# State space: the skip term as a TensorE product with a diagonal, delta times input formed on VectorE

### What does this kernel compute?

```
h = layernorm(x) * (1 + ca) + sa
dbc = h @ W_in.T;  delta_lr, Bm, Cm = split(dbc, [64, 80])
delta = softplus(delta_lr @ W_dt.T + b_dt)
# scan over the sequence, for each channel and each of 16 states:
state = exp(delta * A) * state_before + delta * Bm * h
y = sum over states(state * Cm) + h * D          # h * D is the skip term
x = x + ga * y
```

### What does the change do?

The skip term no longer has a tile of its own: once, before the batches, VectorE forms four diagonal matrices of D, and TensorE multiplies the input tile with them into the PSUM sum, a plain matrix product where a product with the identity in transposing form stood. The product of delta and input moves from GpSimd's stream, after units 30, 32, 34 and 36, to VectorE's, after units 28, 30, 32 and 34; for the first batch it comes after the four `add_soft`.

```diff
-    skip_out = m.sb("skip_out", [P, 2, SEQ])
+    skip_diag = m.sb("skip_diag", [P, KT, P])
...
-        def u_of(f, par, j):
-            pool.wait_ge(s["delta_done"], f * KT + j + 1)
-            at_least(pool, s["misc_full"], f * PIECES)
-            nc.gpsimd.tensor_tensor(u[:, j], delta[:, par, j], gated_h[:, par, j], ALU.mult).then_inc(s["u_done"], 1)
...
-                if more and i in (30, 32, 34, 36):
-                    u_of(b + 1, 1 - par, (i - 30) // 2)
...
-                at_least(act, s["skip_done"], (f - 1) * KT)
+                at_least(act, s["skip_summed"], (f - 1) * KT)
...
+        for j in range(KT):
+            nc.vector.tensor_scalar(skip_diag[:, j], ident[:], skip[:, j:j + 1], None, ALU.mult).then_inc(s["const_set"], 1)
...
+        def u_of(f, par, j):
+            dve.wait_ge(s["delta_done"], f * KT + j + 1)
+            at_least(dve, s["misc_full"], f * PIECES)
+            nc.vector.tensor_tensor(u[:, j], delta[:, par, j], gated_h[:, par, j], ALU.mult).then_inc(s["u_done"], 1)
...
-        def skip_of(b, par, j):
-            at_least(dve, s["skip_summed"], b * KT + j - 1)
-            nc.vector.tensor_scalar(skip_out[:, j % 2], gated_h[:, par, j], skip[:, j:j + 1], None,
-                                    ALU.mult).then_inc(s["skip_done"], 1)
...
-                if i in (10, 11, 18, 19):
-                    skip_of(b, par, (10, 11, 18, 19).index(i))
...
+                    if i in (28, 30, 32, 34):
+                        u_of(b + 1, 1 - par, (i - 28) // 2)
...
-        def sum_skip(b, j):
-            pe.wait_ge(s["skip_done"], b * KT + j + 1)
+        def sum_skip(b, par, j):
             for t in range(TT):
-                last = nc.tensor.matmul(y_ps[t][:, j * P:(j + 1) * P], skip_out[:, j % 2, t * P:(t + 1) * P], ident[:],
-                                        start=False, stop=False, is_transpose=True, skip_group_check=True)
+                last = nc.tensor.matmul(y_ps[t][:, j * P:(j + 1) * P], gated_h[:, par, j, t * P:(t + 1) * P], skip_diag[:, j],
+                                        start=False, stop=False, skip_group_check=True)
...
-                if i in (13, 14, 21, 22):
-                    sum_skip(b, (13, 14, 21, 22).index(i))
+                if i in (14, 15, 21, 23):
+                    sum_skip(b, par, (14, 15, 21, 23).index(i))
```

More of the change, by code:

```diff
@@ L227, in state_space @@
         "scaled_done", "c_stored", "c_in0", "c_in1", "c_in2", "c_in3", "diag_done", "decay_done", "drive_full", "scan_done", "out_done",
-        "skip_done", "skip_summed", "summed", "x_added")}
+        "skip_summed", "summed", "x_added")}
     block = m.ctx.enter_context(nc.Block())
@@ L235, in state_space @@
     CONSTS = 6
-    NCONST = 4
+    NCONST = 4 + KT
     SCALED = [n for n in range(NSTATE) if n % 3]
@@ L354, in step @@
                 diag_of(0, 0, 1)
-                for j in range(KT):
-                    u_of(0, 0, j)
                 rstd_of(1)
@@ L544, in step @@
                     add_soft(0, 0, j)
+                for j in range(KT):
+                    u_of(0, 0, j)
                 for t in range(TT):
```

### Where does the old version spend its time?

The page is one execution under the profiler, slowest core; times in us unless marked ns, Lnnn a source line. Parts: engine busy times, 40 slices in busy tenths (PEclk is TensorE's granted clock), DMA queues, the critical chain, the costliest instruction groups (busy, mean ns, idle before and its releaser), DMA issues. The chain is left out here.

```text
span 3197.0 us, 58697 instructions
## 1 busy us (share of the span) xinstructions
PE 2687.2 (84%) x18432; PEld 2178.5 (68%) x18433; DVE 2074.6 (65%) x3411; ACT 1634.1 (51%) x4177; POOL 1580.7 (49%) x1459
## 2 busy tenths in 40 slices
PE   6388888888886924999989999599999999289988
PEld 1277777777774723777767777388888888268866
DVE  2389898889884565888878887344444444334455
ACT  0488788777863312888878888511111111023322
POOL 0289999899995622555555555211222221270053
PEclk9599999999997956999999999799999999599989
DMA  3212221222124321111111110411222221475477
GB/s 160 63 51 80 87 67 54 81 84 70 44 64 135 115 72 63 51 41 60 48 49 48 57 45 25 131 42 48 76 77 76 76 67 47 179 211 164 163 234 233
DMA packets 139015, 282.92 MB, mean 88 GB/s; under 512 B 19490, under 2 KB 21026, under 8 KB 137572
## 3 DMA queue, kind: packets, MB, share of 16 engines
q1 hardware_dynamic: 126484, 238.56, 22.2%
q0 software_dynamic: 12256, 40.90, 4.1%
HBM read 188.77 MB, written 90.64 MB: 87 GB/s over the span
## 5 line engine op out<-in xcount | busy, mean ns | idle before, releaser
L345 POOL TENSOR_TENSOR state_out<-state,c_row 128x512 f32<-128x512 f32 x512 | 656.3, 1315 | 69.0 <-DVE state L516 49.8
L516 DVE TENSOR_TENSOR_SCAN state<-decay,drive_ps 128x512 f32<-128x512 f32 x512 | 599.3, 1203 | 89.4 <-PE drive_ps L643 65.2
L1339 POOL TENSOR_TENSOR a_prob<-a_prob,a_inv 128x512 f32<-128x512 f32 x256 | 291.6, 1139 | 298.3 <-DVE a_inv L1536 298.3
L1412 ACT ACTIVATE a_prob<-a_prob,a_top 128x128 f32<-128x128 f32 x1024 | 397.1, 394 | 69.1 <-DVE a_top L1522 68.1
L430 ACT ACTIVATE decay<-delta,a_neg 128x512 f32<-128x512 f32 x512 | 355.4, 715 | 79.9 <-DVE state L516 79.4
L654 PE MATMUL y_ps<-ssm_ident,state_out 128*128 128x128 f32 x2048 | 319.2, 283 | 50.1 <-POOL state_out L345 39.7
L654 PEld LDWEIGHTS y_ps<-ssm_ident,state_out 128*128 128x128 f32 x2048 | 238.0, 144 | 109.7 <-POOL state_out L345 89.0
L424 ACT ACTIVATE u_times_b<-delta_xT,bT 128x512 f32<-128x512 f32 x320 | 228.2, 713 | 5.8 <-PE drive_ps L645 5.8
L2007 ACT CAST f_a_hi<-f_turned 128x512 fp32r<-128x512 f32 x64 | 34.5, 589 | 379.6 <-PE f_turned L2227 379.6
L645 PE MATMUL drive_ps<-ssm_ident,u_times_b 128*128 128x128 f32 x1280 | 203.2, 285 | 24.5 <-ACT u_times_b L424 13.3
L643 PE MATMUL drive_ps<-diag_b,delta_xT 128*128 128x128 f32 x1536 | 206.4, 278 | 6.7 <-issue 3.7
(11 more groups left out here) (341 smaller groups left out, 6733.7 us busy)
## 6 DMA issues: line engine op xcount, KB each, us to landing
c_row<-scratch_c_rows SPq DMA_DIRECT2D x128, 256.0 KB, 3.1
m_x<-scratch_sorted_h SPq DMA_DIRECT2D x72, 256.0 KB, 2.6
scratch_sorted_y<-m_y SPq DMA_DIRECT2D x72, 256.0 KB, 2.1
wmod_sb<-in_L_wmod SPq DMA_DIRECT2D x2, 6144.0 KB, 24.9
x_in<-in_x_rows SPq DMA_DIRECT2D x8, 1024.0 KB, 6.0
x_res<-in_x_rows SPq DMA_DIRECT2D x8, 1024.0 KB, 6.5
scratch_x<-x_res SPq DMA_DIRECT2D x8, 1024.0 KB, 5.5
b_x<-scratch_x SPq DMA_DIRECT2D x8, 1024.0 KB, 7.0
```

What stands on the lines that cost most here:

```text
L345: nc.gpsimd.tensor_tensor(out_n[:, i % RING], state[:, i % RING], c_row[:, n % 4], ALU.mult).then_inc(s["out_done"], 1)
L516: nc.vector.tensor_tensor_scan(state[:, slot], decay[:, slot], drive_ps[bank_of(i)][:], 0.0, ALU.mult, ALU.add).then_inc(s["scan_done"], 1)
L1339: nc.gpsimd.tensor_tensor(prob[:, i], prob[:, i], inv[:, i].rearrange("p (a k) -> p a k", k=1).broadcast_to([P, 4, P]), ALU.mult).then_inc ...
L1412: last = nc.scalar.activation(prob[:, i, k], prob[:, i, k], ACT.Exp, scale=-1.0, bias=top[:, i, k:k + 1], accum_out=sums[:, i, k:k + 1])
```

### How long did it take before?

| what | value |
|---|---|
| time, median of 3 runs | 3206.96 us (3205.64 to 3210.55) |
| the profiled execution, its own time | 3199.12 us |
| span of the profiled execution | 3197.0 us |
| mean granted TensorE clock | 0.922 of full speed |
| busy over the whole span: TensorE | 2687.2 us (84%) |
| VectorE | 2074.6 us (65%) |
| ScalarE | 1634.1 us (51%) |
| GpSimd | 1580.7 us (49%) |
| busy in the 90 us from 360 to 450 us, inside the state-space block: TensorE | 78.15 us |
| VectorE | 81.52 us |
| ScalarE | 75.37 us |
| GpSimd | 82.60 us |

### What was predicted before the run?

GpSimd was taken to bound most of a batch, TensorE the units with projections, VectorE next. 2.5 us in each of seven batches, 17.5 us, less about 1 us lost in the first: 16.5 us less, 3190 us, range 3170 to 3210.

### Faster or slower?

The kernel needs nearly the same time, 0.39% less.

The changed kernel takes 3194.91 us (median of 6 runs, 3189.88 to 3198.76), the kernel before 3206.52 us beside it (6 runs, 3203.87 to 3210.55). The ratio is 0.9961, 95% interval 0.9948 to 0.9974: 11.6 us less, where 16.5 us less was predicted. The profiled execution took 3189.88 us with a span of 3187.9 us at a mean granted clock of 0.925; it is the fastest of the six. The profiled execution of the kernel before, 3199.12 us, is shorter than any of its six timed runs, so the traces are compared by stretches of the state-space block and not by their whole length.

What follows compares the result with a forecast made beforehand.

Steps and rivals of the forecast that it cites:

- GpSimd sets the pace through most of a batch: State-space block: GpSimd ran almost without a gap from 402.92 us to before 477.68 us; in the units before, TensorE is last.
- Of 5.6 us of GpSimd's work, 2.5 us a batch arrive: Four products of 1.40 us leave GpSimd; VectorE becomes the next limit, so 2.5 us arrive in each of seven batches.
- VectorE comes out 0.8 us lighter: Per batch, VectorE loses four skip multiplications, 4.9 us, and takes four products priced at 1.03 us each, 4.1 us.
- The skip products cost TensorE 0.9 us a batch, partly hidden: 16 plain skip products a batch: weight loads go from 141 towards 195 ns, 0.9 us, partly hidden.
- The first batch loses about 1 us: In the first batch the products of delta and input wait for all four `add_soft`, losing about 1 us.
- The strongest way to a slower kernel: VectorE sets the pace, its products double to 8.2 us: 3.3 us more in seven batches, about 3230 us; slower: 0.13.

### Why the forecast of 16.5 us less was near, and where its steps missed

**The main cause.** The kernel became faster because the product of delta and input left GpSimd. With that move alone it took 3191.3 us against 3206.1 us, ratio 0.9958 (0.9945 to 0.9972), the whole of the measured 11.6 us; with the skip term changed alone it took 3205.0 us, ratio 0.9999 (0.9990 to 1.0008).

**GpSimd sets the pace through most of a batch: held.** That was read from a stretch of 74 us in which GpSimd hardly paused. In that part of a batch, behind the projections, the time fell by 1.5 us, from 61.0 to 59.5 us, when the product moved, alone or with the rest of the change.

**Of 5.6 us of GpSimd's work, 2.5 us a batch arrive: too high.** The 2.5 us were a judgement and not added up from rows. In the traces the seven stretches from one `add_y` (VectorE's adding of a batch's sum to x) to the next are together 11.1 us shorter with the whole change, 1.6 us each: 0.5 to 2.2 us in the first five and 2.6 us in each of the last two. VectorE takes the rest back and becomes the limit, as the forecast said. In the part behind the projections it was idle for 4.7 of 61.0 us before and for 0.9 of 59.5 us after: 3.8 us of its idle time went, and 2.3 us of work came, since the four products lie in its own stream, 0.67 us each. With the product left out on every engine the kernel took 3177.6 us, 13.7 us less than with the move alone, and that part of the batch took 57.6 us.

GpSimd's multiplications next to the products went from a median of 1.29 us to 1.64 us; nine of them took 14.1 us, and 12.9 us with the products left out. GpSimd waits for VectorE right behind them (0.3 to 0.4 us before each of three multiplications) and VectorE hardly pauses, so this loss seems to be off the path there; no run shows it alone. The Trainium skill, page "SBUF — State Buffer", section "Who interferes with whom", says that a VectorE instruction with two SBUF inputs contends with a GpSimd instruction that reads SBUF; the trace agrees, and here the wait fell on GpSimd, while VectorE's products stayed at 0.67 us.

**VectorE comes out 0.8 us lighter: the right sign from two terms that were off.** The products were priced by `add_soft`, an addition of two tiles on VectorE, at its mean of 1.03 us, and took 0.67 us. The skip multiplications, 4.9 us a batch, were counted as relief, but this mean of 1.22 us mixes 0.46 us with rows of up to 3.9 us that hold a wait, and in a batch that prepares the next they lie in units 10 to 19, where TensorE is last. With the skip product made a transposing one of the input with the identity (the factor D left out), the kernel differs from the one with the move alone, in such a batch, only by VectorE's missing skip multiplications: a batch took 99.87 us, as with them (99.89 us). Only the last batch, which has no projections for a next one, gained: 85.6 us before, 85.2 us with the product moved alone, 83.0 us with the whole change. There one skip multiplication took 3.88 us against 0.46 us for another, while GpSimd ran seven multiplications without a pause and was then idle for 1.49 us (rows of VectorE, then of GpSimd, in the kernel before):

```profile
883.00 3.88 DVE L521 TENSOR_SCALAR skip_out<-gated_h,skip_d 128x512 f32<-128x512 f32 x1
...
887.93 0.46 DVE L521 TENSOR_SCALAR skip_out<-gated_h,skip_d 128x512 f32<-128x512 f32 x1
```

```profile
877.89 8.70 POOL L345 TENSOR_TENSOR state_out<-state,c_row 128x512 f32<-128x512 f32 x7
888.09 6.54 POOL L345 TENSOR_TENSOR state_out<-state,c_row 128x512 f32<-128x512 f32 x5 [1.49 <-DVE state L516]
```

**The skip products cost TensorE 0.9 us a batch, partly hidden: the step that failed, with half of the cost.** Only a longer weight load was counted, 195 in place of 141 ns. But a plain float32 product is recorded twice where a transposing one is recorded once, 256 records in place of 128 in all, and a group of four takes 0.89 in place of 0.43 us: 1.8 us a batch. The row of the drive products with the diagonal, which are plain ones too, had already shown it, as 1248 loads for half as many products. About 0.9 us of the 1.8 us reached the time of a batch, since the products stand among the projections, where TensorE is last: at a granted clock of 1.00 (2.4 GHz) that part took 41.3 us with the plain products, in three batches of four, and 40.3 to 40.4 us with the transposing ones. That this equals the figure of the forecast is chance. With products in one pass at the same place the kernel took 3187.5 us, and with the plain ones moved to units 51 to 57 it took 3186.1 us, 7.4 and 8.8 us under the whole change by the medians. So the skip half of the change lost in the batches with projections about what it gained in the last, and brought nothing. The Trainium skill, page "TensorE: Matmul & The Clock Gate", section "Terms", gives the transposing mode as four times faster for FP32; in this kernel, with 128-column products, the measured factor is two, and the measurement decides.

**The first batch loses about 1 us: held for the whole change, not for the move alone.** The first turned tile came 1.3 us later after the first norm's scale (43.1 against 41.9 us), and `add_y` of that batch came 0.8 us later with the whole change, but 0.2 us earlier with the move alone.

**The total was near in part by luck.** The gain of a batch was put 0.9 us too high, VectorE's products were cheaper than priced, the relief of the skip multiplications was worth nothing before the last batch, and the plain products cost TensorE twice as much; these partly cancel.

**The strongest way to a slower kernel, products at double the 1.03 us, did not occur:** they took 0.67 us, and it was GpSimd that slowed down.

What stays open: whether another place for VectorE's products, where GpSimd is not slowed or VectorE has idle time, would bring more. That was not tried.

### What carries over to other kernels?

Where two engines are nearly full and share the pace, moving work from one to the other brings at most the idle time that the relieved engine had caused in the other, less the price of the work there (here 3.8 us of idle time gone, 2.3 us of work added, 1.5 us gained in the part behind the projections). Look at the old engine's rows beside the moved work, too. Before a vector operation is folded into a TensorE product, count the records per product of the nearest like product in the trace, and not only the duration of one, and ask which engine is last at that place. Work removed from an engine that waits there anyway (here 4.9 us a batch of skip multiplications) brought nothing, and a product put where TensorE is last cost time. Before parts of two traces are compared, look at the granted clock in each: here it made up to 0.5 us of 40 us, as much as some of the effects sought.

### What did the runs show of the hardware that was not expected?

A plain float32 product of 128 x 128 takes two records and 0.22 us of TensorE's stream (0.89 us for four), a transposing one one record and 0.11 us (0.43 us for four), at full granted clock. A multiplication of two SBUF tiles on VectorE kept its own duration of 0.67 us, while the median of GpSimd's beside it went from 1.29 to 1.64 us; an addition of two SBUF tiles on VectorE in the same stretch took 1.64 us once a batch and 0.66 us otherwise, so the wait can also fall on VectorE. A multiplication of one SBUF tile by a column on VectorE took 0.46 us or up to 3.88 us, the latter beside an unbroken run of GpSimd: it was held for longer than one GpSimd instruction (1.24 us), and GpSimd did not slow down.
